# ALiBi attention and gated output on eight cores: slope terms of heads 4 to 15 and whole-tile masks moved from matmuls into the bias of the exponential

## The edit

For heads 4 to 15 the slope term goes from the table matmul into the exponential's bias, one column of it for each head, so that one exponential of 512 columns becomes four of 128. Of these steps only those on the diagonal (48 of 241) keep a second matmul, now with the triangular mask alone. The four heads of group 0 keep the table, which is now loaded once in the first stage. For the far heads the mask of a whole 128x128 tile (256 steps) goes from a matmul of 128 columns into the bias: the exponential of the step is split into one of 128 columns and one of the rest where there is a rest (192 of them). The constants loaded in the first stage grow by the table of group 0 (128 x 1536, bf16) and by the bias columns. In the table of places a near step outside of group 0 gets a weight of 1.6 instead of 0.75, and all the others' shares of the places shrink accordingly.

```diff
--- before.py
+++ after.py
...
@@ -64,23 +65,27 @@
 
 def _const_tables(par):
     p = np.arange(128)
-    posq = np.zeros((128, 4, 32), np.float32)
+    posq = np.zeros((128, 128 + NT), np.float32)
     for c in range(4):
         for i in range(NT):
-            posq[:, c, 2 * i] = 128 * (2 * i + par) + p - (1024 * c + 1023)
-            posq[:, c, 2 * i + 1] = 128 * (2 * i + 1 - par) + p - (1024 * c + 1023)
-    mask = np.zeros((128, 2, 128), np.float32)
-    mask[:, 0, :] = np.where(p[:, None] > p[None, :], NEG, 0.0)
-    mask[:, 1, :] = NEG if par == 0 else 0.0
-    near = np.zeros((NGRP, 128, NOFF_MAX, 4, 128), np.float32)
+            posq[:, 32 * c + 2 * i] = 128 * (2 * i + par) + p - (1024 * c + 1023)
+            posq[:, 32 * c + 2 * i + 1] = 128 * (2 * i + 1 - par) + p - (1024 * c + 1023)
+    for i in range(NT):
+        posq[:, 128 + i] = posq[:, 32 * (i // 4) + 2 * i + 1] + (NEG if par == 0 else 0.0)
+    mask = np.zeros((128, 4, 128), np.float32)
+    mask[:] = np.where(p[:, None] > p[None, :], NEG, 0.0)[:, None, :]
+    near = np.zeros((128, NOFF_0, 4, 128), np.float32)
+    posn = np.zeros((128, NGRP, NOFF_MAX, 4), np.float32)
     for a in range(NGRP):
         for o, (other, m) in enumerate(NEAR_OFFS[a]):
             rel = -2 * m if not other else ((1 - 2 * m) if par == 0 else (-1 - 2 * m))
             d = (128 * rel + p[:, None] - p[None, :]).astype(np.float32)
             for k in range(4):
-                near[a, :, o, k, :] = np.where(d > 0, NEG, SLOPES[4 * a + k] * d)
-    return (posq.reshape(128, 128), mask.reshape(128, 256).astype(bfdt),
-            near.reshape(NGRP, 128, NOFF_MAX * 512).astype(bfdt))
+                if a == 0:
+                    near[:, o, k, :] = np.where(d > 0, NEG, SLOPES[k] * d)
+                posn[:, a, o, k] = NEG if rel > 0 else SLOPES[4 * a + k] * (128 * rel + p - 64)
+    return (posq, mask.reshape(128, 512).astype(bfdt), near.reshape(128, NOFF_0 * 512).astype(bfdt),
+            posn.reshape(128, NGRP * NOFF_MAX * 4))
 
 
 def _head_at(p):
@@ -172,7 +177,7 @@
     for k in range(16):
         put(PANEL * O0 - 1, "aload", k)
 
-    weight = [0.75 * (u["n1"] - u["n0"]) + 5.0 for u in UNITS]
+    weight = [(1.6 if u["near"] and u["a"] else 0.75) * (u["n1"] - u["n0"]) + 5.0 for u in UNITS]
     total = sum(weight)
     first, mid, last = PANEL + 76, F0 * PANEL, O0 * PANEL - 90
 
@@ -189,8 +194,6 @@
         k = u["n1"] - u["n0"]
         assert t0 - 56 > PANEL * (u["top"] + 1) + 6
         put(t0 - 56, "uload", u["u"])
-        if u["near"] and u["i"] == 0:
-            put(t0 - 57, "tload", u["a"])
         if not u["near"] and u["c"] == 0:
             put(t0 - 20, "bias", u["h"])
         for s in range(k):
...
@@ -280,8 +284,10 @@
 
     c_ident = sb(st0, "c_ident", 128, BF16)
     c_ones = sb(st0, "c_ones", 128, BF16)
-    c_mask = sb(st0, "c_mask", 256, BF16)
-    c_posq = sb(st0, "c_posq", 128, F32)
+    c_mask = sb(st0, "c_mask", 512, BF16)
+    c_near = sb(st0, "c_near", NOFF_0 * 512, BF16)
+    c_posn = sb(st0, "c_posn", NGRP * NOFF_MAX * 4, F32)
+    c_posq = sb(st0, "c_posq", 128 + NT, F32)
     c_fb = sb(st0, "c_fb", 32, F32)
     c_fbh = sb(st0, "c_fbh", 32, F32)
     kt = sb(st0, "kt", 32 * 128, BF16)
...
@@ -543,10 +548,6 @@
                     w = wq[_head_at(p)] if k < 128 else wo[p]
                     e.dma_start(out=wstg[k % 2][:], in_=w[:, 1024 * qd:1024 * (qd + 1)]
                                 ).then_inc(s_wl[k % 2], 16)
-                for k in turn("tload", at):
-                    if k >= 2:
-                        e.wait_ge(s_sc, UNITS[64 + 16 * (k - 1)]["n0"])
-                    e.dma_start(out=tnear[k % 2][:], in_=near[k]).then_inc(s_tl[k % 2], 16)
                 for k in turn("uload", at):
                     u = UNITS[k]
                     stored = 4 * (u["top"] + 1)
@@ -633,20 +634,19 @@
                     u = UNITS[s["u"]]
                     if s["first"]:
                         e.wait_ge(s_ul[u["u"] % 3], 16 * (u["u"] // 3 + 1))
-                        if u["near"]:
-                            e.wait_ge(s_tl[u["a"] % 2], 16 * (u["a"] // 2 + 1))
                     if k >= 2:
                         e.wait_ge(s_ex, k - 1)
                     lo, hi, x = s["lo"], s["hi"], s["extra"]
+                    nearest = u["near"] and u["a"] == 0
                     m = e.matmul(scb[k % 2][:, lo:hi], kt[:, 128 * s["slot"]:128 * (s["slot"] + 1)],
-                                 qu[u["u"] % 3][:, lo:hi], start=True, stop=(x is None))
-                    if u["near"]:
-                        m = e.matmul(scb[k % 2][:], c_ident[:],
-                                     tnear[u["a"] % 2][:, 512 * x:512 * (x + 1)],
+                                 qu[u["u"] % 3][:, lo:hi], start=True, stop=not (nearest or x == 0))
+                    if nearest:
+                        m = e.matmul(scb[k % 2][:], c_ident[:], c_near[:, 512 * x:512 * (x + 1)],
                                      start=False, stop=True)
-                    elif x is not None:
-                        m = e.matmul(scb[k % 2][:, lo:lo + 128], c_ident[:],
-                                     c_mask[:, 128 * x:128 * (x + 1)], start=False, stop=True)
+                    elif x == 0:
+                        n = 512 if u["near"] else 128
+                        m = e.matmul(scb[k % 2][:, lo:lo + n], c_ident[:], c_mask[:, 0:n],
+                                     start=False, stop=True)
                     m.then_inc(s_sc, 1)
                 for k in turn("value", at):
                     s = STEPS[k]
@@ -778,14 +778,28 @@
                     if k >= 4:
                         e.wait_ge(s_av, k - 3)
                         e.wait_ge(s_ac, k - 3)
-                    if u["near"]:
+                    if u["near"] and u["a"] == 0:
                         e.activation(pp[k % 4][:], scb[k % 2][:], AF.Exp).then_inc(s_ex, 1)
+                    elif u["near"]:
+                        b = 4 * (NOFF_MAX * u["a"] + s["extra"])
+                        for h in range(4):
+                            m = e.activation(pp[k % 4][:, 128 * h:128 * (h + 1)],
+                                             scb[k % 2][:, 128 * h:128 * (h + 1)], AF.Exp,
+                                             bias=c_posn[:, b + h:b + h + 1])
+                        m.then_inc(s_ex, 1)
                     else:
                         if s["first"] and u["c"] == 0:
                             e.wait_ge(s_bs, u["h"] - NNEAR + 1)
                         b = 32 * u["c"] + s["slot"]
-                        e.activation(pp[k % 4][:, lo:hi], scb[k % 2][:, lo:hi], AF.Exp,
-                                     bias=bsl[u["h"] % 2][:, b:b + 1]).then_inc(s_ex, 1)
+                        if s["extra"] == 1:
+                            x = 128 + s["slot"] // 2
+                            m = e.activation(pp[k % 4][:, lo:lo + 128], scb[k % 2][:, lo:lo + 128],
+                                             AF.Exp, bias=bsl[u["h"] % 2][:, x:x + 1])
+                            lo += 128
+                        if lo < hi:
+                            m = e.activation(pp[k % 4][:, lo:hi], scb[k % 2][:, lo:hi], AF.Exp,
+                                             bias=bsl[u["h"] % 2][:, b:b + 1])
+                        m.then_inc(s_ex, 1)
                 for k in turn("qev", at):
                     e.wait_ge(s_mm, k + 1)
                     if k >= 2:
...
```

More of the change, by code:

```diff
@@ L58 @@
 NOFF_MAX = max(len(o) for o in NEAR_OFFS)
+NOFF_0 = len(NEAR_OFFS[0])
 def _own_rows(par):
@@ L229, in build_nc @@
     fb = din("fb", [128, 32], F32)
-    posq = din("posq", [128, 128], F32)
-    mask = din("mask", [128, 256], BF16)
-    near = din("near", [NGRP, 128, NOFF_MAX * 512], BF16)
+    posq = din("posq", [128, 128 + NT], F32)
+    mask = din("mask", [128, 512], BF16)
+    near = din("near", [128, NOFF_0 * 512], BF16)
+    posn = din("posn", [128, NGRP * NOFF_MAX * 4], F32)
     ident = din("ident", [128, 128], BF16)
@@ L270, in build_nc @@
     s_th, s_t1, s_gt, s_gst = sem("s_th"), sem("s_t1"), sem("s_gt"), sems("s_gst", 2)
-    s_tl, s_ul = sems("s_tl", 2), sems("s_ul", 3)
+    s_ul = sems("s_ul", 3)
     s_bs = sem("s_bs")
@@ L312, in finish @@
             e.wait_ge(s_kve, 32)
-            e.wait_ge(s_const, 16 * 5)
+            e.wait_ge(s_const, 16 * 7)
             e.wait_ge(s_fbh, 1)
@@ L341, in _ @@
                     if t == 0:
-                        for dst, s_ in ((c_ident, ident), (c_ones, ones), (c_mask, mask),
+                        for dst, s_ in ((c_ident, ident), (c_ones, ones), (c_mask, mask), (c_near, near), (c_posn, posn),
                                         (c_posq, posq), (c_fb, fb)):
@@ L479, in build_nc @@
     stX = ExitStack()
-    tnear = [sb(stX, f"tnear{i}", NOFF_MAX * 512, BF16) for i in range(2)]
     qu = [sb(stX, f"qu{i}", 512, BF16) for i in range(3)]
@@ L487, in build_nc @@
     ust = [sb(stX, f"ust{i}", 512, BF16) for i in range(2)]
```

(6 more changed lines are left out.)

## The program it belongs to

```python
xn = layernorm(x)                                   # x: (4, 4096, 4096)
q  = (xn @ Wq).reshape(b, s, 32, 128)               # 32 heads
k, v = split(xn @ Wkv)                              # one key/value head of 128, shared by all
scores = einsum('bqhd,bkd->bhqk', q, k) * 128 ** -0.5
bias = slopes[h] * (key_pos - query_pos)            # slopes[h] = 2 ** (-(h + 1) / 4)
scores = where(key_pos <= query_pos, scores + bias, -inf)
out = softmax(scores) @ v                           # (b, s, 4096)
s_ = out @ Wo
w  = qweight * scales + scaled_zeros                # (4096, 32, 128), groups of 128
g  = silu(xn @ w.T + ffn_bias)
return x + s_ * g
```

## Baseline

| | |
|---|---|
| median of 3 runs | 3901.34 us (3895.88 to 4491.57) |
| profiled execution | 3894.29 us, span 3892.8 us (cores 3885.5 to 3892.8) |
| granted TensorE clock, mean over the span, all cores | 0.966 to 0.969 |
| PE busy | 3593.5 us (92%) |
| DVE busy | 2244.2 us (58%) |
| ACT busy | 1376.4 us (35%) |
| chain that ended last | PE 85%, of it the dense matmul at L627 67% |
| PE idle before the score and value matmuls (L641, L658), all together | 1.7 and 1.8 us |
| DVE reciprocal (L719) | x128, 3352 ns each |
| dequantizing on ACT (L768) | x512, 481 ns each |
| table matmul of 512 columns (L644), mask matmul of 128 (L648) | x283 recorded, x512 |

### Its profile

How to read it: one execution, slowest core, us unless ns; L and a number is a source line. 1 busy time by engine, 2 the same in 40 slices (tenths; PEclk the granted TensorE clock), 3 DMA queues, 4 the chain that set the end, 5 groups by cost and what they waited for, 6 DMA issues and landing times.

```text
span 3892.8 us, 64413 instructions; the slowest of 8 cores (3885.5 to 3892.8 us)
## 1 busy us (share of the span) xinstructions
PE 3593.5 (92%) x18939; PEld 1807.3 (46%) x19282; DVE 2244.2 (58%) x3564; ACT 1376.4 (35%) x2379; POOL 294.2 (8%) x276
## 2 busy tenths in 40 slices
PE   3555699999999999999999999999994999999999
PEld 2444445554444444445544444444442444444444
DVE  4555336767767777777778888888771112222111
ACT  3444334444555555565553344444440000000000
POOL 0000010111110111100000000000000111111110
PEclk8777799999999999999999999999998999999999
DMA  5444332222222222322223333333227555555554
GB/s 197 152 152 152 121 105 83 84 84 81 81 77 79 80 72 71 90 67 82 75 86 100 103 94 99 87 88 95 85 69 223 183 172 170 172 170 171 171 172 128
DMA packets 261104, 449.57 MB, mean 115 GB/s; under 512 B 91936, under 2 KB 174112, under 8 KB 256544
## 3 DMA queue, kind: packets, MB, share of 16 engines
q1 hardware_dynamic: 260768, 445.42, 38.0%
HBM read 361.45 MB, written 83.89 MB: 114 GB/s over the span
## 4 chain that ended last, share of the span: by engine, by line
PE 85%; SPq 1%; issue 1%; DMA 1%; DVE 0%; POOL 0%; DVEq 0%; POOLq 0%
PE dnb L627 67%; PE avb L658 6%; PE scb L641 6%; PE scb L644 2%; PE dtb L673 1%; SPq L593 1%; PE scb L648 1%; PE smb L665 1%; PE smb L666 1%; DMA gth<-gst 0%; DMA rx<-xqt 0%; DMA ath<-ust 0%; DMA wstg<-wq 0%; SPq L544 0%; DVE rcp L719 0%
## 5 line engine op out<-in xcount | busy, mean ns | idle before, releaser
L627 PE MATMUL dnb<-act,wpan 128*128 128x512 bf16 x11994 | 3033.7, 380 | 70.9 <-DVE rt L749 34.5
L627 PEld LDWEIGHTS dnb<-act,wpan 128*128 128x128 bf16 x12288 | 1185.0, 98 | 1377.6 <-issue 68.3
L705 DVE TENSOR_TENSOR acc<-acc,pp 128x512 f32<-128x512 f32 (+3 forms) x1289 | 794.2, 616 | 463.5 <-ACT pp L787 336.2
L787 ACT ACTIVATE pp<-scb,bsl 128x512 bf16<-128x512 f32 (+3 forms) x1129 | 665.7, 590 | 701.6 <-PE scb L648 238.5
L811 POOL CAST wpan<-wstg 128x1024 bf16<-128x1024 f32 x256 | 283.8, 1115 | 3444.8 <-PE dnb L627 2518.5
L749 DVE SCALAR_TENSOR_TENSOR rt<-dnb,rg 128x512 f32<-128x512 f32 x128 | 88.6, 692 | 738.6 <-PE dnb L627 674.9
L641 PE MATMUL scb<-qu,kt 128*128 128x512 bf16 (+3 forms) x1397 | 475.1, 340 | 1.7
L658 PE MATMUL avb<-pp,vt 128*128 128x512 bf16 (+3 forms) x1395 | 474.3, 340 | 1.8
L719 DVE RECIPROCAL rcp<-smb 128x512 f32<-128x512 f32 x128 | 429.1, 3352 | 15.9 <-PE smb L666 14.9
L782 ACT ACTIVATE pp<-scb 128x512 bf16<-128x512 f32 x288 | 171.8, 596 | 515.2 <-PE scb L644 474.6
L373 PE MATMUL trb<-c_ident,xn 128*128 128x128 bf16 x1024 | 94.5, 265 | 218.9 <-DVE xt L393 86.0
(11 more groups left out here) (43 smaller groups left out, 1420.4 us busy)
## 6 DMA issues: line engine op xcount, KB each, us to landing
wstg<-wq SPq DMA_DIRECT2D x128, 512.0 KB, 4.5
qws<-qw SPq DMA_DIRECT2D x128, 512.0 KB, 4.0
wstg<-wo SPq DMA_DIRECT2D x128, 512.0 KB, 5.9
xb<-xq SPq DMA_DIRECT2D x16, 2048.0 KB, 8.9
xb<-xr SPq DMA_DIRECT2D x16, 2048.0 KB, 9.1
rx<-xqt SPq DMA_DIRECT2D x128, 256.0 KB, 3.6
out<-ro SPq DMA_DIRECT2D x128, 256.0 KB, 3.8
qth<-qst SPq DMA_DIRECT2D x128, 128.0 KB, 2.0
```

Of the source, the lines that this page charges most:

```text
L627: m = e.matmul(dnb[d % 2][:], wpan[p % 2][:, 128 * j:128 * (j + 1)], act_cols(c, j), start=(j == 0), stop=(j == 31))
L705: e.tensor_tensor(out=acc[u % 2][:, lo:hi], in0=acc[u % 2][:, lo:hi], in1=pp[k % 4][:, lo:hi], op=ALU.add).then_inc(s_ac, 1)
L787: e.activation(pp[k % 4][:, lo:hi], scb[k % 2][:, lo:hi], AF.Exp, bias=bsl[u["h"] % 2][:, b:b + 1]).then_inc(s_ex, 1)
```

## Forecast, written ahead of the run

TensorE was taken to bound the kernel: 3901 us less 56 for removed matmuls, plus 2 for constants and 4 for stalls, about 3851, taken as 3848 us after two executions of 3894 and 3896; 8 in 10 between 3836 and 3882.

## Timing with the edit

Faster: a run takes 1.3% less time than it did.

The changed kernel took 3846.0 us as median, most of its runs 3845.4 to 3846.5; the ratio to the kernel before is 0.9865, 95% interval [0.9836, 0.9893], so 1.35% or about 53 us faster. (Some executions of either kernel took 4000 to 4500 us while one die ran at a lower clock; the comparisons leave those out.)

A forecast was written before the change was run, and what follows sets the result against it.

The forecast's parts named there:

- The added work on ScalarE: Near and far exponentials, split into pieces: 210 us more over 241 near steps and 50 us over 192 far ones, staying hidden.
- the wider places for the near steps: Near steps outside group 0: about 13 places, some 3.4 us apart; ScalarE needs about 2.5 us of that, so waits stay hidden.
- the chances: Whole kernel's time: faster by over 2% 0.02, within 2% 0.92, slower by over 2% 0.06.
- What bounded the kernel: Where the change acts: TensorE, busy 596.73 of 600 us among far steps and 497.21 of 500 among near ones, full clock.
- The price of a matmul: Removed matmuls on TensorE, start-to-start: 193 tables at 0.22 us, 42 us; 256 masks at 0.055 us, 14 us; together 56 us.
- The far term: Split far exponentials on ScalarE: a 367 ns piece less 106 ns, 260 ns more each, 50 us over 192.
- the near term: Near steps on ScalarE: one exponential of 596 ns becomes four of 367, 872 ns more each, 210 us over 241 steps.
- The strongest way to slower: Near steps: value matmuls wait for longer exponentials, all 872 ns exposed, 4055 us; slower by over 2% had chance 0.06.
- the denser far steps: Far steps 11% closer, VectorE from 71% to about 79% busy; 4 us of small TensorE stalls, including the last units.
- VectorE's block of 4 us: Reciprocal and product among the far steps: the four probability buffers bridge it, with less to spare.
- the larger constants at the start: Start of the kernel: a few more constants to load may cost 2 us.
- the prediction's own sum: Whole kernel: 3901 less 56, plus 2, plus 4, about 3851 us; taken as 3848 since two executions took 3894 and 3896.

## Looking back

### Where the prediction was right, and where it was wrong

In short: the gain is the removed matmul columns, taken from a TensorE without idle time, and its size was forecast. Three steps failed. The added work on ScalarE was put at 260 us and was 156; the wider places for the near steps were counted on to hide it and were not needed; and the chances were nearly all put on "within 2%", though the sum held a gain. None of the three moved the time by more than a few us: the work on ScalarE was hidden.

**What bounded the kernel.** The prediction held that TensorE, full to 99% at full clock while the others had time left, turns each removed matmul into time. That is the cause of the outcome, and shown: with all exponentials and places changed but the removed matmuls put back (adding zeros), the kernel ran 1.0001 times the time before; with them out it ran 0.9865 times, 3846 us where it had been 3895 to 3901.

**The price of a matmul.** It is to be taken from one start to the next and not from the mean duration: a mask of 128 columns lasts 219 ns in the table of lines but the next matmul starts 55 ns after it. 193 table matmuls at 0.22 us and 256 masks at 0.055 gave 56 us. From the first dense matmul to the last tanh, the change with the near steps' weight left at 0.75 (the old places) took 55.8 us less than the kernel before, and with only the far heads' 256 masks taken out it took 14.2 us less, 55 ns each. The Trainium skill, page "TensorE: Matmul & The Clock Gate", section "Wait — 56ns, not 53.3ns?", has 56 ns between matmuls of 128 columns; these 55 ns agree. Taking the 219 ns would have promised 56 us for the masks alone.

**The step that failed: what ScalarE pays.** The prediction reckoned 872 ns more for a near step (four pieces of 367 for one of 596), 210 us over 241 steps, and 50 us for the split far exponentials, 260 together, all hidden. ScalarE's busy time rose by 155.9 us. Both terms were too large. Busy time in the pages of the kernel with only the far masks moved, and of that with only the near slopes moved (1376.4 us before):

```profile
PE 3579.4 (92%) x18689; PEld 1793.1 (46%) x19026; DVE 2245.6 (58%) x3564; ACT 1403.2 (36%) x2571; POOL 295.6 (8%) x276
```

```profile
PE 3571.2 (93%) x19089; PEld 1787.3 (46%) x19089; DVE 2256.5 (59%) x3564; ACT 1505.5 (39%) x3102; POOL 293.8 (8%) x276
```

The far term was 26.8 us and not 50, the near term 129.1 and not 210. The prediction added up mean durations as if pieces stood one after another, but pieces that follow each other without a wait overlap, so four take 1.14 us instead of 1.47. The timeline of ScalarE, core 0 of the changed kernel (start us, us, then the group), shows it:

```profile
2401.89 1.14 ACT L786 ACTIVATE pp<-scb,c_posn 128x128 bf16<-128x128 f32 x4 [2.54 <-PE scb L641]
```

That is 545 ns more than the single exponential and not 872, 131 us over 241 steps. A split far exponential overlaps with its rest in the same way. It could have been read before: the page of the kernel before had 512 dequantizing activations at 481 ns, 246 us, in a busy time of 209.3. With eight pieces of 64 columns in place of four the overlap was larger still (1928 of them at 354 ns in 425 us). The Trainium skill, page "ScalarE: Activation LUTs", section "What ACT_TABLE_LOAD costs", says that back-to-back ACTIVATEs overlap by about 93 ns; here 4 times 367 less 1140 is 328 ns in three joints, 109 each, and 8 times 354 less 1750 is 1082 ns in seven, 155 each, so it is no fixed amount and the measured numbers decide. The same section of the Trainium skill gives 93 ns more for a bias given by pointer, which agrees: 686 against 596 ns for 512 columns.

**The strongest way to slower.** It was that every value matmul waits for its exponential in TensorE's fixed order, so that a longer ScalarE chain comes through, 4055 us if in full. With four pieces it did not come through: even with the near steps at their old places, 2.8 us apart, TensorE was busy 700 of 700 us among them. The new places with the old exponentials and all matmuls took 2479.0 us from the first dense matmul to the last tanh, and with the longer exponentials added 2480.3, so these cost at most 1.3 us. With eight pieces instead of four (ScalarE 568 of 700 us busy) that part of the kernel grew by 2.3 us, in waits before eleven of the value matmuls. So twelve places between score and value matmul and four probability buffers carry an exponential of 1.14 us in full, and one of 1.75 us nearly; the feared mechanism is real and begins there. What a still longer one costs wasn't found.

**The places.** The prediction counted on the new weights to hide the longer exponentials (a near step every 3.4 us, of which ScalarE needs 2.5), and priced the denser far steps at 4 us of small PE stalls together with the last units. The first half failed: the old weights would have done, with a near step every 2.8 us, and with them the kernel takes 3841 us, 5 less than the change. The second half held: the new weights by themselves, on the kernel before, lengthen the part from the first dense matmul to the last tanh by 2.7 us, and in the change the loss is 3.5 us. The mechanism is the one that was named: VectorE's block of 4 us for reciprocal and product, for which the four probability buffers no longer quite suffice. Around one stall in the changed kernel, core 2, VectorE, then ScalarE, then TensorE (start us, us, group, idle before):

```profile
723.59 3.35 DVE L719 RECIPROCAL rcp<-smb 128x512 f32<-128x512 f32 x1
727.18 0.69 DVE L724 TENSOR_TENSOR ust<-avb,rcp 128x512 bf16<-128x512 f32 x1 [0.24 <-DVE rcp L719]
727.79 3.57 DVE L705 TENSOR_TENSOR acc<-acc,pp 128x512 f32<-128x512 f32 x4
```

```profile
729.20 0.37 ACT L796 ACTIVATE pp<-scb,bsl 128x128 bf16<-128x128 f32 x1 [2.49 <-DVE acc L705]
729.47 1.00 ACT L800 ACTIVATE pp<-scb,bsl 128x256 bf16<-128x256 f32 x2
```

```profile
728.46 0.81 PE L628 MATMUL dnb<-act,wpan 128*128 128x512 bf16 x3
730.08 0.27 PE L641 MATMUL scb<-qu,kt 128*128 128x256 bf16 x1 [0.81 <-ACT pp L800]
```

The additions stand still for 4.2 us (723.59 to 727.79), the four probability buffers fill up, the exponential waits 2.49 us for one, and with only two score buffers the second score after it finds none free: TensorE waits 0.81 us. One stall was followed like this. Of the ten score matmuls on core 5 of the changed kernel that start late by 0.08 us or more, eight start 5 to 8 us after a reciprocal has begun, as here (6.5 us); the other two, at 1707 and 1728 us, were not followed. With the old places no score matmul on that core starts late.

**The ends.** 2 us for the larger constants at the start: the first dense matmul began at 473.6 us instead of 471.9 (means over eight cores), 1.7 us. It varies by 4 us between cores of one run, but the means of all kernels fall in two groups: 472.5 to 473.6 us for the five with the larger constants, 471.2 to 471.9 for the three that don't load the table of group 0 there. The part behind the last tanh took 942.7 us instead of 940.8, 1.9 more, for which the prediction had no term and no run shows a reason. So the sum of 56 less 2 less 4, about 50, stands beside 48.7 as the mean over the cores' spans (3889.0 to 3840.3). That 3848 us came within 2 us of 3846 is in part luck: the prediction's own sum gave 3851, lowered by 3 with an eye on two executions, and the ends alone move by 2 us.

**The call.** The number forecast a gain: 3848 us lies 47 us below the lowest time of before (3895), and most times of one kernel lie within 7 us of each other. But the chances put 0.92 on "within 2%" and 0.02 on faster by more. By the 2% line that is what came. As a statement on direction the call failed: the gain of 1.35% stands clear of its interval (0.9836 to 0.9893), and the sum behind it, of matmuls taken from an engine with no idle time, should have been called faster and not same.

### What to carry to other kernels

When one engine is full, price what you take from it by start-to-start times, and ask of the engine that gets the work only whether it still has time left within the distance that the buffers give; here 156 us more on ScalarE cost at most 1.3 us. A group of small back-to-back instructions costs less than its count times the mean: compare busy time with count times mean in the table of lines. When a schedule is loosened to make room for new work, try the old one as well: the room given to the near steps was taken from the far steps, where a 4 us block on VectorE had just fitted.

### What was not expected of the hardware

Activations on ScalarE overlapped more with 64 columns in a row of eight than with 128 in a row of four: each piece kept the engine busy 286 ns of its 369 with 128 columns (275.6 us for 964) and 220 ns of 354 with 64 (424.8 us for 1928), so halving the columns of a piece and doubling their number raised the time of a step from 1.14 to only 1.75 us. A second point is on reading: PE's idle time understates its stalls. In the changed kernel the wait before the score matmul at 730.08 us (core 2) shows as 0.81 us, but from the third dense matmul's end of issue (728.46 plus 3 times 0.216, so 729.11) to 730.08 it is 0.97, since the tail of a matmul still counts as busy; gaps shorter than that tail show only as idle time before the weight loads.
